# Eps as a third triple of the layer norm's statistics, and the shift computed on POOL, in a four-layer graph kernel

### What does this kernel compute?

```python
def _layernorm(x, axis=-1, eps=1e-05):
    m = jnp.mean(x, axis=axis, keepdims=True)
    v = jnp.var(x, axis=axis, keepdims=True)
    return (x - m) / jnp.sqrt(v + eps)

x = _layernorm(x + _L0_gnn_ref(x, adj, W, bias, prelu_a))          # adj @ (x W) + bias, PReLU
x = _layernorm(x + _L1_gnn_ref(x, adj, eps, W1, b1, W2, b2))       # ((1 + eps) x + adj @ x), MLP of two layers
x = _layernorm(x + _L2_gnn_ref(x, nodemask, adj, W))               # softmax((x W) x^T * adj, masked) @ x
x = _layernorm(x + _L3_gnn_ref(x, adj, ...))                       # conv of 17 taps, exp(-dist) * adj @ msg, GRU gates
```

### What was edited?

For the first three norms and the fourth:

- The tile of statistics gets nine numbers for each block in place of six. The last three are set once, at the start, by DVE, to (0, 0, P * EPS), for the fourth norm (0, 0, 4 * P * EPS). bn_aggr reads all nine, and what it writes as variance has eps in it. The addition of eps on DVE (L723, L922), its tile and its hand-over are gone; POOL's power reads the variance from the statistics.
- In the first three norms DVE writes the negated mean of the second graph's blocks right behind their statistics. POOL, behind its second power, multiplies it with rstd into shift. The operation of DVE that made shift (L729), which stood behind the normalization of the first graph, is gone.

The additions of eps are 17, the operations for shift 6.

```diff
-                self.bn6 = own("bn6", [P, 4, blocks, 6])
+                self.bn6 = own("bn6", [P, 4, blocks, 9])
-                self.var_eps = own("var_eps", [P, 4, blocks])
+                self.minus_mean = own("minus_mean", [P, 3, tiles])
...
             def rsqrt(n, p, g):
                 pool.wait_ge(sem(f"var{n}"), 2 * p.k + g + 1)
-                pool.tensor_tensor(p.rstd[:, n, graph_tiles(g)], p.var_eps[:, n, graph_tiles(g)],
+                pool.tensor_tensor(p.rstd[:, n, graph_tiles(g)], p.stats[:, n, graph_tiles(g), 1],
                                    minus_half[:, 0:tiles], ALU.pow).then_inc(sem(f"rstd{n}"), 1)
+                if g == 1:
+                    pool.wait_ge(sem(f"rstd{n}"), 2 * p.n)
+                    pool.wait_ge(sem(f"minus_mean{n}"), p.n)
+                    pool.tensor_tensor(p.shift[:, n, graph_tiles(g)], p.minus_mean[:, n, :],
+                                       p.rstd[:, n, graph_tiles(g)], ALU.mult)\
+                        .then_inc(sem(f"shift{n}"), 1)
...
+            def eps_triples(p):
+                dve.memset(p.bn6[:, :, :, 6:8], 0.0)
+                dve.memset(p.bn6[:, 0:3, :, 8], P * EPS)
+                dve.memset(p.bn6[:, 3, :, 8], 4 * P * EPS).then_inc(sem("eps_triples"), 1)
...
             def statistics(n, p, g, z):
                 if g == 0:
+                    dve.wait_ge(sem("eps_triples"), p.n)
                     dve.wait_ge(sem(f"z{n}"), p.n)
                 for i in here:
-                    op = dve.bn_stats(p.bn6[:, n, i, :], block_of(z, i))
+                    op = dve.bn_stats(p.bn6[:, n, i, 0:6], block_of(z, i))
...
                     op = dve.bn_aggr(p.stats[:, n, i, :], p.bn6[:, n, i, :])
-                op.then_inc(sem(f"stats{n}"), 1)
-                dve.wait_ge(sem(f"stats{n}"), count)
-                dve.tensor_scalar(p.var_eps[:, n, graph_tiles(g)], p.stats[:, n, graph_tiles(g), 1], EPS, None, ALU.add)\
-                    .then_inc(sem(f"var{n}"), 1)
-
-            def shift(n, p):
-                dve.wait_ge(sem(f"rstd{n}"), 2 * p.n)
-                dve.scalar_tensor_tensor(out=p.shift[:, n, tiles:blocks], in0=p.stats[:, n, tiles:blocks, 0], scalar=-1.0,
-                                         in1=p.rstd[:, n, tiles:blocks], op0=ALU.mult, op1=ALU.mult)\
-                    .then_inc(sem(f"shift{n}"), 1)
+                op.then_inc(sem(f"var{n}"), 1)
+                if g == 1:
+                    dve.wait_ge(sem(f"var{n}"), count)
+                    dve.tensor_scalar(p.minus_mean[:, n, :], p.stats[:, n, graph_tiles(g), 0], -1.0, None, ALU.mult)\
+                        .then_inc(sem(f"minus_mean{n}"), 1)
...
             zero_bias()
             selecting_rows()
+            eps_triples(a)
+            eps_triples(b)
             bias_in_parts(0, GATE_BIAS, True)
...
             norm0(a)
-            shift0(a)
             residual0(b)
```

More of the change, by code:

```diff
@@ L338, in rsqrt @@
                 pool.wait_ge(sem(f"var{n}"), 2 * p.k + g + 1)
-                pool.tensor_tensor(p.rstd[:, n, graph_tiles(g)], p.var_eps[:, n, graph_tiles(g)],
+                pool.tensor_tensor(p.rstd[:, n, graph_tiles(g)], p.stats[:, n, graph_tiles(g), 1],
                                    minus_half[:, 0:tiles], ALU.pow).then_inc(sem(f"rstd{n}"), 1)
+                if g == 1:
[4 more added lines that the diff above has]
+                        .then_inc(sem(f"shift{n}"), 1)
             def rsqrt3(p, lo, hi):
                 pool.wait_ge(sem("var3"), step(p, lo, hi))
-                pool.tensor_tensor(p.rstd[:, 3, lo:hi], p.var_eps[:, 3, lo:hi], minus_half[:, 0:hi - lo], ALU.pow)\
+                pool.tensor_tensor(p.rstd[:, 3, lo:hi], p.stats[:, 3, lo:hi, 1], minus_half[:, 0:hi - lo], ALU.pow)\
                     .then_inc(sem("rstd3"), 1)
@@ L753, in statistics0 @@
                 statistics(0, p, g, p.z0)
-            def shift0(p):
-                shift(0, p)
             def norm0(p):
@@ L767, in statistics1 @@
                 statistics(1, p, g, p.z1)
-            def shift1(p):
-                shift(1, p)
             def norm1(p):
@@ L804, in statistics2 @@
                 statistics(2, p, g, p.z2)
-            def shift2(p):
-                shift(2, p)
             def norm2(p):
@@ L914, in statistics3 @@
                 for i in range(lo, hi):
-                    op = dve.bn_stats(p.bn6[:, 3, i, :], p.y3[:, i, :])
+                    op = dve.bn_stats(p.bn6[:, 3, i, 0:6], p.y3[:, i, :])
                 op.then_inc(sem("bn6_3"), 1)
@@ L919, in statistics3 @@
                     op = dve.bn_aggr(p.stats[:, 3, i, :], p.bn6[:, 3, i, :])
[L920 to L923, removed]
+                op.then_inc(sem("var3"), 1)
             def norm3(p, lo, hi):
@@ L945, in _ @@
             statistics0(b, 1)
-            shift0(b)
             residual1(a)
@@ L950, in _ @@
             norm1(a)
-            shift1(a)
             bias_in_parts(GATE_BIAS, SUMMED_ROWS, False)
@@ L959, in _ @@
             invert_sums(a)
-            shift1(b)
             residual2(a)
@@ L964, in _ @@
             norm2(a)
-            shift2(a)
             weigh_scores(b, 0)
@@ L976, in _ @@
             base_xc(a)
-            shift2(b)
             low_features(a)
```

### Where does the old version spend its time?

How to read it: one execution, slowest core, us unless ns; L and a number is a source line. 1 busy time by engine, 2 the same in 40 slices (tenths; PEclk the granted TensorE clock), 3 DMA queues, 4 the chain that set the end, 5 groups by cost and what they waited for, 6 DMA issues and landing times.

```text
span 110.5 us, 1496 instructions; the slowest of 8 cores (107.7 to 110.5 us)
## 1 busy us (share of the span) xinstructions
PE 85.3 (77%) x504; PEld 72.1 (65%) x504; DVE 78.7 (71%) x226; ACT 49.3 (45%) x108; POOL 46.4 (42%) x63
## 2 busy tenths in 40 slices
PE   1861399589679919998798789799999999999100
PEld 1740386448535915955497799689999999889000
DVE  5103729866989999888549999847760499788991
ACT  0411027525429629383999523769800333332400
POOL 7017002725399932729999639304500002002221
PEclk9999859999999998599999999999999999999955
DMA  2989998000000000000000000000000000100102
GB/s 43 222 246 238 371 337 308 28 0 9 0 0 0 0 0 3 0 0 3 0 6 0 0 0 0 0 0 6 0 0 0 0 0 9 47 0 4 43 0 95
DMA packets 2464, 5.57 MB, mean 50 GB/s; under 512 B 276, under 2 KB 1044, under 8 KB 2328
## 3 DMA queue, kind: packets, MB, share of 16 engines
q1 hardware_dynamic: 2016, 4.85, 14.4%
q10 hardware_dynamic: 440, 0.62, 2.2%
HBM read 4.95 MB, written 0.52 MB: 50 GB/s over the span
## 4 chain that ended last, share of the span: by engine, by line
DVE 38%; PE 32%; ACT 8%; issue 7%; DMA 7%; POOL 5%; POOLq 1%; DVEq 0%
PE bank L1212 10%; PE bank L1255 9%; DMA bias_raw<-in_bias_rows 7%; POOL rstd L339 5%; DVE shift L729 4%; ACT room L461 4%; PE bank L1160 3%; PE bank L1042 3%; DVE bn L716 3%; DVE bias_rest L704 2%; PE bank L1028 2%; DVE bias_parts L703 2%; DVE room L745 2%; DVE stats L720 2%; DVE bias_parts L705 2%
## 5 line engine op out<-in xcount | busy, mean ns | idle before, releaser
L339 POOL TENSOR_TENSOR rstd<-var_eps,minus_half 128x2 f32<-128x2 f32 x12 | 8.7, 728 | 23.3 <-DVE var_eps L723 23.1
L1212 PE MATMUL bank<-conv_h,w_hi 128*128 128x256 f32 x52 | 15.1, 291 | 1.2 <-DVE conv_l L814 1.2
L1212 PE MATMUL bank<-conv_l,w_hi 128*128 128x256 f32 x52 | 14.7, 283 | 0.0
L1212 PE MATMUL bank<-conv_h,w_lo 128*128 128x256 f32 x52 | 14.7, 283 | 0.0
L345 POOL TENSOR_TENSOR rstd<-var_eps,minus_half 128x2 f32<-128x2 f32 (+1 forms) x5 | 3.2, 640 | 26.1 <-DVE var_eps L922 26.1
L311 POOL TENSOR_TENSOR w_lo<-w_raw,w_hi 128x384 fp32r<-128x384 f32 (+1 forms) x13 | 12.8, 1009 | 1.2 <-ACT w_hi L566 1.2
L1212 PEld LDWEIGHTS bank<-conv_h,w_hi 128*128 128x128 f32 x52 | 9.8, 189 | 1.7 <-DVE conv_l L814 1.6
L1212 PEld LDWEIGHTS bank<-conv_h,w_lo 128*128 128x128 f32 x52 | 9.8, 189 | 0.0
L1212 PEld LDWEIGHTS bank<-conv_l,w_hi 128*128 128x128 f32 x52 | 9.8, 189 | 0.0
L1028 PE MATMUL bank<-bias_parts,part_rows 96*128 96x512 bf16 x14 | 5.6, 402 | 4.0 <-DVE bias_parts L707 4.0
L729 DVE SCALAR_TENSOR_TENSOR shift<-stats,rstd 128x2 f32<-128x2 f32 x6 | 6.0, 992 | 2.0 <-POOL rstd L339 2.0
(11 more groups left out here) (152 smaller groups left out, 246.0 us busy)
## 6 DMA issues: line engine op xcount, KB each, us to landing
w_raw<-in_w_split SPq DMA_DIRECT2D x1, 1280.0 KB, 14.7
adjt<-in_adj_t SPq DMA_DIRECT2D x4, 256.0 KB, 6.5
adj<-in_adj SPq DMA_DIRECT2D x2, 512.0 KB, 10.9
w_raw<-in_w_split SPq DMA_DIRECT2D x1, 576.0 KB, 15.4
x_in<-in_x ACTq DMA_DIRECT2D x2, 256.0 KB, 7.7
out_x<-room SPq DMA_DIRECT2D x3, 128.0 KB, 1.7
w_vec<-in_w_full SPq DMA_DIRECT2D x1, 320.0 KB, 9.0
out_x<-room SPq DMA_DIRECT2D x2, 64.0 KB, 1.5
```

The source lines that it names most:

```text
L339: pool.tensor_tensor(p.rstd[:, n, graph_tiles(g)], p.var_eps[:, n, graph_tiles(g)], minus_half[:, 0:tiles], ALU.pow).then_inc(sem(f"rstd{n ...
L1212: op = pe.matmul(out.rearrange("p (g n) -> p g n", g=2), block_of(wp, w), part[which][:, :, k:k + half], start=(at == 0 and n == 0), stop= ...
```

### How long did it take before?

| | |
|---|---|
| median of 3 runs | 111.6 us (111.33 to 112.16) |
| the profiled execution | 112.25 us, span of its slowest core 110.5 us |
| spans of the eight cores | 107.7 to 110.5 us |
| PE busy | 85.3 us (77%) |
| DVE busy | 78.7 us (71%) |
| ACT busy | 49.3 us (45%) |
| POOL busy | 46.4 us (42%) |

### What did the forecast say?

Up to 70 us a chain crossing DVE, POOL, ACT and PE bounds the kernel, then PE alone to 99 us. 6.4 us off, less 1.5, 1.5 and 0.4, leaves 3.0: 108.6 us, range 106.9 to 110.6.

### Did it help?

The edit saved 3.5% of the run time.

| | before | after |
|---|---|---|
| median of 4 runs, us | 111.88 (111.33 to 112.72) | 108.11 (107.51 to 108.35) |
| ratio | | 0.9648, 95% interval 0.9571 to 0.9726 |
| span of the slowest core, us | 110.5 | 106.5 |
| DVE busy, us | 78.7 | 73.0 |
| POOL busy, us | 46.4 | 48.1 |

The kernel is 3.5% faster. The forecast was 108.6 us.

What follows compares the result with a forecast made beforehand.

Steps and rivals of the forecast that it cites:

- The two gains that it named: On the chain: six shift multiplications leave DVE, 4.6 us; additions of eps go, 1.5 us in layers and 0.35 in tail.
- The shift was dear for the operation beside it and not for its own work: Layer norms: DVE's two-column multiplication lasts 1.21 us, ending with POOL's 1.26 us addition; one that size on POOL takes 0.20.
- the shift's term: Layer norms: DVE's six multiplications for shift make 4.2% of the chain, 4.6 us, taken off by moving them to POOL.
- POOL's own multiplications: POOL in the layer norms: six multiplications with their waits, 6 x 0.25 = 1.5 us set against the gain.
- collisions that only move: POOL's long additions partly slow the next SBUF operations, layer 0's residual and the bias splitting: 1.5 us against the gain.
- ACT would begin about 0.9 us sooner: Layer norms: POOL's multiplication stands ahead of its long addition, so ACT begins about 0.9 us sooner at each such norm.
- What the additions of eps were worth: Chain: 0.17 us and a 0.02 hand-over each; eight in the layers, 1.5 us, and two in the tail, 0.35 us.
- A busy PE: At 60 to 70 us: some of the gain meets a PE already busy, another 0.4 us lost.
- The way to the other side: Collisions move to DVE's next operation; shorter waits lower PE's clock for queries and scores: 113 us; slower by over 1%, 0.04.

### Why was the prediction right: two gains, and give-backs in other places than named?

The prediction was 108.6 us in a range of 106.9 to 110.6, and the kernel took 108.11 us against 111.88. The two gains that it named are there, and the sum is close; but part of that is luck, since one gain was counted too small, and the losses set against the gains came partly in other places and by another way than it said.

**The main cause.** The change is two gains, each of which shows alone: thirteen additions of eps with their hand-overs no longer lie between the statistics and the power, and the shift no longer waits behind POOL's long operations. With eps as a third triple alone, the shift left on DVE, the kernel took 109.91 us against 111.80 (ratio 0.981). With the shift on POOL alone, the additions of eps left in, it took 110.21 (0.984). That 1.9% and 1.6% make just the 3.5% of the whole is in part chance, since each is uncertain by 0.6%. In the stages of the profiles (all but that of a's attention, where the clock differs) eps alone won 2.7 us, the shift alone 1.6 and both together 3.7, so that about 0.6 us is lost between them.

**The shift was dear for the operation beside it and not for its own work; right.** The prediction said that DVE's multiplication of two columns took 1.21 us since POOL's long addition began just before it. With the kernel before changed in nothing but that POOL waits for the shift before it starts its long operation, the shift took 0.16 us in place of 1.08 (medians of six), and the kernel 109.61 us (ratio 0.9805). This is the rule of the Trainium skill, in "SBUF — State Buffer", section "Who interferes with whom": a DVE instruction with two inputs in SBUF contends with a POOL instruction that reads SBUF, and "issue order, not op shape, decides who blocks". By that rule, the trace agrees: the shift has two such inputs, and it ended 0.02 us behind the addition.

**What the shift's term came to; right in sum.** The prediction took 4.6 us off for the six shifts, and set 1.5 us for POOL's own multiplications and 1.5 us for collisions that only move, which leaves 1.6 us. The 4.6 us were the time of five of the six shifts and not of all (0.67, 1.21, 1.21, 0.95 and 0.62 us on the chain); the sixth, of 1.21 us in layer 1 of pair b, did not lie on it. It also said that ACT would begin about 0.9 us sooner at each of these norms: from the start of POOL's second power to ACT's start it was 1.8 to 2.0 us and is 1.0 to 1.1 in four of the six, on every core. In the first two it is 1.0 to 1.8, since there ACT on some cores was still at its own work. With the shift on POOL alone the kernel won 1.8 us by the ratio (95% interval about 1.1 to 2.4 us). The give-backs are seen one by one: the split of the bias takes 7.54 us in place of 7.11 in the full change (its first cast, which lay beside POOL's work before too, takes 1.53 us in place of 1.38, its fourth operation 1.65 in place of 1.10, and its last 0.83 in place of 1.10); on three of the eight cores POOL's first multiplication takes 0.60 us in place of 0.20 beside DVE's residual; and with the shift alone on POOL, a negation on DVE fell into POOL's low weights and took 0.84 us in place of 0.17. The first of those multiplications in the trace of the kernel after:

```profile
19.85 0.75 DVE L752 SCALAR_TENSOR_TENSOR room<-room,one_minus_a,x_in 128x512 f32<-128x512 f32 x1
20.05 0.60 POOL L344 TENSOR_TENSOR shift<-minus_mean,rstd 128x2 f32<-128x2 f32 x1
...
20.68 0.88 ACT L485 ACTIVATE room<-room,shift,rstd 128x128 f32<-128x128 f32 x2 [0.91 <-POOL shift L344]
```

Here POOL is the one that waits: it ends 0.05 us behind DVE's residual, which had begun first. That residual of layer 0 was named as an operation that would get longer; it got shorter, 0.75 us in place of 1.29 on the slowest cores. A larger give-back, of a cast, stands below with the busy PE.

**What the additions of eps were worth; too small.** This step was mis-sized. The prediction counted eight additions in the layers and two in the tail as lying on the chain of waits, 1.85 us in all, before anything was set against them. With them alone gone, the kernel won 1.9 us by the medians and 2.1 by the ratio (1.5 to 2.8), which by itself would not set it apart from 1.85. The stages of the profile do: 2.0 us in the layers, where 1.5 had been counted, and 0.60 us in the tail, where 0.35 had been. In the layers it was ten of twelve (six of them, 1.14 us, ahead of the split of the bias). In the tail it was three of five. The chain shows the last one nowhere, because it lies in a piece called "issue": 1.13 us from 106.37 us on, ahead of the last power. The timeline of the kernel before has in it:

```profile
107.09 0.18 DVE L919 BATCH_NORM_AGGREGATE stats<-bn 128x2 f32<-128x6 f32 x1
107.31 0.15 DVE L922 TENSOR_SCALAR var_eps<-stats 128x1 f32<-128x1 f32 x1
107.38 0.34 DVE L928 TENSOR_SCALAR room<-room,stats,rstd 128x128 f32<-128x128 f32 x1
107.54 0.58 POOL L345 TENSOR_TENSOR rstd<-var_eps,minus_half 128x1 f32<-128x1 f32 x1 [1.17 <-DVE var_eps L922]
```

and that of the kernel after:

```profile
103.34 0.20 DVE L917 BATCH_NORM_AGGREGATE stats<-bn 128x2 f32<-128x9 f32 x1
103.45 0.30 DVE L923 TENSOR_SCALAR room<-room,stats,rstd 128x128 f32<-128x128 f32 x1
103.61 0.55 POOL L351 TENSOR_TENSOR rstd<-stats,minus_half 128x1 f32<-128x1 f32 x1 [0.96 <-DVE stats L917]
```

From the aggregation's start to the power's start it was 0.45 us, and it is 0.27; the nine numbers cost 0.02 us.

**A give-back that was not named.** Alone, eps won 1.14 us ahead of the split of the bias and the shift on POOL 2.37; together they won 2.78 and not 3.51. In the full change DVE stands idle there, 2.65 us on the slowest core and 1.11 or more on every one, until PE has made layer 1's output for pair a. That idle time exists on no core before, nor with eps alone, where DVE came to the same residual last. The way through layer 1 had passed from DVE to the one by ACT and PE. It is shown from the other side too: with the full change but POOL's multiplication behind its long operation, DVE waited the same 2.65 us, ACT began 1.28 us later than in the full change (4.27 us from the first statistics in place of 2.99 on the slowest cores), and the kernel took 110.58 us (ratio 0.985).

**A busy PE; the size was near, the reason was another.** 0.4 us was set against the gain because part of it would meet a PE that is busy already, at 60 to 70 us. The stretch from the low features to the end of PE does take 35.11 us in place of 34.75. But in that place PE does not work more, it waits longer, for a cast of DVE that now falls on POOL's operations. Timeline of the kernel before:

```profile
59.94 2.73 POOL L361 TENSOR_TENSOR room<-room 96x512 f32<-96x512 f32 x2
62.89 0.29 DVE L833 CAST conv_h<-x_in 128x272 fp32r<-128x272 f32 x1
63.79 0.38 PE L1212 MATMUL bank<-conv_h,w_hi 128*128 128x256 f32 x1 [0.85 <-DVE conv_l L814]
```

and of the kernel after:

```profile
57.22 2.90 POOL L367 TENSOR_TENSOR room<-room 96x512 f32<-96x512 f32 x2
58.91 1.36 DVE L831 CAST conv_h<-x_in 128x272 fp32r<-128x272 f32 x1
60.89 0.39 PE L1203 MATMUL bank<-conv_h,w_hi 128*128 128x256 f32 x1 [1.65 <-DVE conv_l L812]
```

The cast took 0.29 us on all eight cores before and takes 1.36 us on all eight after; PE's wait grew by 0.80 us. With eps alone the cast comes behind POOL's pair and keeps its 0.29 us, with the shift on POOL alone it has the 1.36. The two stages from DVE's first split for the convolution to the end of PE take 45.61 us in the full change and 44.88 with eps alone, 0.73 us more. So this is a collision that moved, as the term of 1.5 us foresaw in kind, and no kernel was run with that pair of POOL's moved out of the way.

**The way to the other side; did not come.** The shorter waits did not leave PE at a lower clock: the attention of pair a took 5.48 us in place of 6.10 (medians of the cores), with the granted clock at 0.69 to 0.74 in its stretches on the slowest cores and 1.00 on one core that took 4.66 us. This 0.6 us is in the profiled executions. Whether the change causes it, or it falls out so from core to core and run to run, no run here settles; the same stage took from 4.66 to 6.29 us within the kernel with eps alone.

### What carries over to other kernels?

When an operation on two columns lasts a microsecond, look in the timeline for the operation of the other engine that ends with it; a wait that puts the short one first costs the long one 0.27 us and won 2% here, with no change of engine. Count tiny hand-over operations in the timeline and not in the chain's shares: the chain hides them in its pieces of "issue", and thirteen of 0.19 us were worth 1.9%. When one engine is relieved, ask at once which other way becomes the later one; the second gain on the same stretch is then worth less than it is alone. And look at what the sooner engine now meets: here a cast far behind the first norms came to lie beside two long operations of POOL and cost PE 0.80 us.

### What was not expected of the hardware?

POOL's power to -1/2 lasts 0.69 to 0.79 us for two columns, but, as far as the profile's spans of POOL go, it does not hold DVE up as the long operations do. Timeline of the kernel with the shift alone on POOL:

```profile
28.91 0.79 POOL L340 TENSOR_TENSOR rstd<-var_eps,minus_half 128x2 f32<-128x2 f32 x1 [0.17 <-DVE var_eps L730]
29.32 0.41 DVE L699 TENSOR_TENSOR bias_raw<-bias_raw 96x256 f32<-96x256 f32 x1
29.77 0.42 DVE L710 CAST bias_parts<-bias_raw 96x512 bf16<-96x512 f32 x1
29.77 0.47 POOL L345 TENSOR_TENSOR shift<-minus_mean,rstd 128x2 f32<-128x2 f32 x1
```

DVE's addition, both inputs in SBUF, begins at 29.32 us inside the power's span and takes the 0.41 us that it took in the kernel before, where the power had ended; the power's 0.79 us is within what it takes in the kernel before. In the full change the same addition, at 30.15 us inside the span of another power, takes 0.41 us too. Right behind it, in the lines above, the cast and POOL's multiplication begin together, and the multiplication takes 0.47 us in place of 0.20. The Trainium skill says in "SBUF — State Buffer", section "Who interferes with whom", that a DVE instruction with two inputs in SBUF contends with a POOL instruction that reads SBUF; for POOL's long additions the traces agree, for the power they do not, and here the measurement decides.

A block of zeros counted zero and weighted with P * EPS beside the two real triples goes through bn_aggr at 0.02 us more for each pair of blocks (0.25 us for two with six numbers, 0.27 with nine).

Operations of DVE with one input were held beside POOL's long ones too, and not only those with two: the cast of 128x272 took 1.36 us in place of 0.29, and the negation of two columns 0.84 in place of 0.17.
